# The ring of gathered rows cut into sixteen parts of two rows in place of eight parts of four

**Profile.** The page is one execution under the profiler, slowest core; times in us unless marked ns, Lnnn a source line. Parts: engine busy times, 40 slices in busy tenths (PEclk is TensorE's granted clock), DMA queues, the critical chain, the costliest instruction groups (busy, mean ns, idle before and its releaser), DMA issues.

```text
span 10378.0 us, 168450 instructions
## 1 busy us (share of the span) xinstructions
PE 7415.7 (71%) x35104; PEld 6006.9 (58%) x35104; DVE 5945.7 (57%) x23656; ACT 4452.6 (43%) x11010; POOL 7671.3 (74%) x8061
## 2 busy tenths in 40 slices
PE   4577767777677777677776777776777777777776
PEld 3465556555556565565655565655666555656565
DVE  6466555565555665555665555655556655556532
ACT  3344444444444444444444444444444444444442
POOL 5777777777777777777777777777777777777772
PEclk7788888888888877887888888788878888887786
DMA  4444444444444444444444444444444444444431
GB/s 115 104 110 110 110 109 113 109 109 111 109 110 109 110 111 109 111 110 109 110 110 110 110 111 109 111 110 110 111 109 110 110 110 109 111 109 109 110 108 30
DMA packets 493988, 1119.91 MB, mean 108 GB/s; under 512 B 178374, under 2 KB 233609, under 8 KB 492778
## 3 DMA queue, kind: packets, MB, share of 16 engines
q0 software_dynamic: 385680, 1053.68, 38.5%
q1 hardware_dynamic: 107098, 53.74, 2.0%
HBM read 1102.53 MB, written 4.28 MB: 107 GB/s over the span
## 4 chain that ended last, share of the span: by engine, by line
POOL 54%; issue 19%; PE 16%; DMA 3%; DVE 3%; ACT 2%; SPq 1%; POOLq 1%; ACTq 0%; DVEq 0%
POOL ring L558 54%; PE wide L738 8%; PE bank L738 7%; DMA ring<-in_tables,idx 3%; ACT ring L586 1%; SPq L427 1%; PE wide L942 0%; POOLq L554 0%; SPq L424 0%; POOLq L555 0%; DVE sim L1216 0%; DVE fidx L1218 0%; PE wide L867 0%; ACT qT L577 0%; DVE sim L1213 0%
## 5 line engine op out<-in xcount | busy, mean ns | idle before, releaser
L558 POOL DMA_INDIRECT ring<-in_tables,idx x8035 | 7665.3, 954 | 2514.5 <-issue 2441.7
L738 PE MATMUL bank<-ring,ident 128*128 128x256 f32 x16070 | 4384.6, 431 | 1118.2 <-ACT ring L586 1078.2
L586 ACT ACTIVATE ring<-ring,wgt 128x256 f32<-128x256 f32 x8035 | 3399.9, 496 | 4038.2 <-DMA ring<-in_tables,idx 3973.2
L738 PEld LDWEIGHTS bank<-ring,ident 128*128 128x128 f32 x16070 | 3400.6, 217 | 1942.2 <-ACT ring L586 1293.0
L1103 DVE COPY kv<-bank 128x256 f32<-128x256 f32 x512 | 213.8, 422 | 1015.0 <-PE bank L738 1007.0
L577 ACT ACTIVATE att<-wide 128x512 f32<-128x512 f32 (+2 forms) x384 | 232.7, 606 | 971.7 <-PE wide L738 533.7
L1257 DVE TENSOR_TENSOR att<-wide,causal 128x384 f32<-128x384 f32 x256 | 130.9, 553 | 722.4 <-PE wide L738 718.7
L867 PE MATMUL wide<-ident,att 128*128 128x128 f32 x768 | 146.8, 343 | 534.7 <-DVE att L1274 534.1
L738 PE MATMUL wide<-att,in_s 128*128 128x64 f32 (+1 forms) x2560 | 506.0, 401 | 22.1 <-ACT qT L577 22.1
L738 PEld LDWEIGHTS wide<-att,in_s 128*128 128x128 f32 (+1 forms) x2560 | 496.3, 311 | 38.7 <-ACT qT L577 32.6
L1216 DVE TENSOR_TENSOR sim<-sim,bank 128x800 f32<-128x800 f32 x512 | 505.3, 987 | 17.7
(11 more groups left out here) (250 smaller groups left out, 9586.1 us busy)
## 6 DMA issues: line engine op xcount, KB each, us to landing
far<-in_tables SPq DMA_DIRECT2D x20096, 1.0 KB
ring<-in_tables,idx POOLq DMA_INDIRECT x8035
adja<-in_adj SPq DMA_DIRECT2D x32, 256.0 KB
adjc<-in_adj SPq DMA_DIRECT2D x32, 256.0 KB
xa<-in_x SPq DMA_DIRECT2D x32, 128.0 KB
out_x<-res SPq DMA_DIRECT2D x32, 128.0 KB
in_s<-in_inT SPq DMA_DIRECT2D x1, 2336.0 KB
fcd_s<-in_fcdT SPq DMA_DIRECT2D x1, 1024.0 KB
```

The lines of the kernel that those rows point to most:

```text
L558: pool.indirect_dma_start(out=ring[:, n % RING, k, :], out_offset=None, in_=tables, in_offset=bass.IndirectOffsetOnAxis(ap=idx[p][:, t, s: ...
L586: last = act.activation(ring[:, n % RING, k, :], ring[:, n % RING, k, :], ACT.Copy, scale=wgt[p][:, t, s:s + 1])
L738: return pe.matmul(out_, lhsT, rhs, start=start, stop=stop)
```

**Starting point.**

- median of the timed runs: 10,366.99 us
- the profiled execution: 10,379.78 us, its span 10,378.0 us
- mean granted TensorE clock: 0.816
- GpSimd (POOL): 7,671.3 us busy, 74%
- TensorE (PE): 7,415.7 us busy, 71%
- VectorE (DVE): 5,945.7 us busy, 57%
- ScalarE (ACT): 4,452.6 us busy, 43%
- chain that ended last, by engine: POOL 54%, issue 19%, PE 16%, DMA 3%, DVE 3%
- DMA: 108 GB/s on average

**Reference program.**

```python
x = x + gnn0(layernorm(x), adj, nodemask)
# L0_ffn, on xn = layernorm(x): (scores, ind) has 16 entries for each node and head
q = (xn @ Wq).reshape(b, n, 8, 128) * 128 ** -0.5
k = einsum('bnhk,bnhkd->bnhd', scores, keys_table[ind])      # ind: (32, 256, 8, 16)
v = einsum('bnhk,bnhkd->bnhd', scores, values_table[ind])
attn = softmax(causal(einsum('bihd,bjhd->bhij', q, k)))
x = x + (attn @ v) @ Wo
x = x + gnn1(layernorm(x), adj)
x = x + slice_attention_with_hydra(layernorm(x))
```

**Modification.**

`PARTS` is the number of parts of a chunk, `KP = K // PARTS` the rows of a part, `RING` the number of parts in the ring. The ring holds 32 rows before and after (8 x 4, 16 x 2). A chunk is handed on in eight pieces in place of four, and there are 16 `arrived` semaphores in place of 8. The gather turns of ScalarE and TensorE end after every fourth part in place of every second, which is after eight rows in both. GpSimd, ScalarE and TensorE each go through 128 part boundaries a batch in place of 64; all other loops take their bounds from the same constants.

```diff
--- before.py
+++ after.py
@@ -42,9 +42,9 @@
     NKV = NKEYS * NKEYS
     ROW = 2 * D
     CH = T * H
-    PARTS = 4
+    PARTS = 8
     KP = K // PARTS
-    RING = 8
+    RING = 16
     FAR = ((0, 0), (0, 2), (0, 4), (1, 4), (1, 6))
     FAR_K = K - 1
     NFAR = [sum(t == side for side, h in FAR) for t in range(T)]
@@ -593,7 +593,7 @@
                         last = act.activation(far[:, g, :], far[:, g, :], ACT.Copy,
                                               scale=wgt[p][:, t, s:s + 1])
                     last.then_inc(S["part_scaled"], 1)
-                    if n % 2:
+                    if n % 4 == 3:
                         yield
 
             def front(b, p):
```

**Effect.** Change in run time: -0.2%.

The kernel takes 10,344.25 us after the change (median of 19 runs, 10,334.69 to 10,353.86) against 10,365.60 us for the kernel before, now also from 19 runs. The ratio is 0.998 with an interval of 0.9974 to 0.9986: 21 us faster, small but real.

The account below looks back on a forecast made before the run. The prediction took GpSimd's gathers to bound the kernel. From 10,367 us it subtracted 3 for waits for a free part and 1.5 behind the last gather, about 10,362 us, range 10,350 to 10,376.

Parts of the forecast that it names:

- GpSimd's gathers bound the kernel: On GpSimd: 8,035 gathers at about 1.25 us each make some 10,080 of the 10,378 us.
- only the number of gathers counts: On GpSimd: 954 ns a gather and gaps of 0.30 us; the change leaves number, size and 32 rows of lookahead alone.
- a finer part shortens the real waits for the ring: GpSimd waiting for TensorE to free a part: 1 to 2 us less for each few real waits, say 3 us.
- the end gains 1 to 2 us: Behind the last gather: the last part is also shorter, 1 to 2 us less, entered as 1.5.
- more part boundaries cost GpSimd nothing: 2,048 more part boundaries, each a wait and an increment; on GpSimd they hide behind the running gather.
- the way to the slower side: At part boundaries: 0.02 us each, 2,048 more add 41 us, giving 10,408 us; slower by over 0.2% had chance 0.08.

**Why the prediction was wrong.**

**The main cause of the 21 us.** It is the hand-over in steps of two rows from the arriving transfers over ScalarE to TensorE. With only this part put back to four rows, and the ring still freed two rows at a time, the kernel took 10,368.0 us, the time of before; with only the freeing put back, it took 10,347.3. With the finer step TensorE waits less for ScalarE, 0.8 us less at each of five turns near the end, and its idle time ahead of the adds fell from 1,118 to 855 us. Where that became time of the kernel: about 17 us ahead of the last batch (with the last batch alone put back to four rows the kernel took 10,351.4 us beside 10,368.0 for the kernel before), and about 4 in the last batch (10,362.3 us with the finer step there alone, beside 10,366.1, a difference that its interval does not part from zero). The first part came by gathers that VectorE holds up less, as told below; that way is read from traces, and no edit isolated it.

**That GpSimd's gathers bound the kernel** was right for all but the last batch. In 30 of the 32 batches the time is 7,530 gathers at 1.25 us, 9,412.5 us, plus what holds them up and one wait of 9.2 us (6.6 after the change) for the ring. The 30 batches are those between the second and the last, cut at their first gathers.

**That only the number of gathers counts** was the step that failed. The prediction took 954 ns a gather and 0.30 us between two as a fixed price, "some 10,080 of the 10,378 us" that the change leaves alone. What another engine adds to a gather, and that the change could take some of it away, it put at nothing. But behind that mean stand gathers held up by VectorE, by 67 us in all if one adds up what their pitches (start to start) exceed 1.25 us by. An undisturbed gather takes 0.946 us. One that meets a long VectorE instruction with two operands in SBUF ends 0.82 us after that instruction does, up to 0.5 us late; beside the candidate sums, short VectorE additions in a row that add the scores of two half-keys, it is up to 0.87 us late. Which gathers are met depends on when VectorE runs, and the hand-over moves that: the second run of sums for the first half of the nodes starts 0.74 us or more after a gather's start in all 30 batches of the new kernel, and at 0.28 to 0.54 in 29 of them with the hand-over alone put back. In the 30 batches the gathers were held up for 64.0 us before and 38.1 after, and of this difference 21.9 us lie beside the candidate sums (25.9 to 4.0). These are two single executions; over eight traces of the two kernels and their variants, the three with the finer hand-over have 33 to 42 us and the five without it 49 to 64, on average 17.8 us apart. That this sum sets the length of those batches follows from the traces, where nothing but the usual gap and the one wait stands between the gathers. It was not isolated by an edit: moving the sums for the first half of the nodes in the old kernel took the 16.2 us lost beside them down to 3.5 and the whole sum from 64.0 to 52.9, and the kernel took 10,364.5 us against 10,366.1, no clear difference. So the idea that these sums alone carry the gain, 16 us, is refuted, and the loss has to be counted over the whole batch.

**That a finer part shortens the real waits for the ring** was right in mechanism and nearly in size. There are two, and they fell from 8.49 to 6.03 and from 9.50 to 6.86 us, 5.1 us together against the 3 forecast. With space asked for every four rows and the hand-over kept at two they were 7.66 and 8.80 us, 3.6 longer together, beside 3 us in the median (10,347.3 against 10,344.3), which is too little for the runs to resolve.

**That the end gains 1 to 2 us** was mis-sized. The prediction counted one shorter part behind the last gather. But in the last batch the turns of adds and those of the attention follow each other in a fixed order, and each of five turns near the end waits 0.8 us less for ScalarE, not only the last: 4.0 us, beside 3.8 us in the median with the finer step in the last batch alone. In the two traces the batch took 496.5 us from its first gather in place of 504.9. Of these 8.4 us the other half is not accounted for; a part is TensorE's clock, at which 16 adds took 3.69 us (granted 1.00) in two of these turns after the change and 5.27 us or more (granted 0.69 or less) before.

**That more part boundaries cost GpSimd nothing** was right. After the change the gap ahead of a gather that opens a part is 0.305 us on average, and that inside a part 0.305 as well. It was the same before the change. The 0.005 us above 0.30 are in every gap, so the 41 us of the way to the slower side had no ground. The usual pitch did rise, from 1.2505 to 1.2524 us, 13.5 us in the 30 batches, but nearly evenly over all gathers, and it was 1.2510 us in another kernel with as many boundaries and 1.2538 in one whose GpSimd waits at half of them. The number of boundaries does not explain it; what does stays open.

**What to carry to other kernels.**

An engine that is busy back to back is not yet at its floor: compare the mean duration of its instruction with the usual one, because the difference, here 954 against 946 ns over 8,035 gathers, may be what a change elsewhere takes away. A finer hand-over between two engines off the critical path can pay in two ways that the sum of waits for space doesn't show: several turns in a fixed order each start sooner, and the work of a third engine moves against the bottleneck (the second is read from traces here and not isolated). When one splits a buffer into smaller parts, release and hand-over are two changes, and putting back one at a time tells in two runs which of them acts.

**What the hardware showed that was not expected.**

- A gather's indirect DMA on GpSimd that meets a long VectorE instruction with two operands in SBUF ends 0.82 us after that instruction: 79 of 79 in the kernel before, where an undisturbed one takes 0.95 us. With one of two operands in PSUM the instruction held up one gather of 734 by more than 0.05 us, and a reciprocal with one operand, 4.15 us long, none. Two operands are not the only case: the multiplication by one number for each node (L1274), with one tensor operand in SBUF, held up 52 of the 82 gathers that met it, by up to 0.14 us.
- For a run of small additions the loss hangs on where the run meets the gather, and the offset alone does not settle it. In all eight traces a run that starts 0.13 to 0.16 us after a gather's start costs it 0.47 to 0.68 us. With the start at 0.28 to 0.34 us it costs either 0.61 to 0.87 us, as mostly in the kernel before, or 0.05 to 0.08, as in 15 of 18 batches with the hand-over alone put back; which of the two stays open. Yet 24 such additions in a row, 3.05 us, cost the gathers inside them 0.10 and 0.02 us.
- The mean granted clock of TensorE is lower in every kernel that hands over two rows at a time in the 30 batches (0.788, 0.790 and 0.792) than in those with four (0.811 to 0.816), and these kernels are the quicker ones. In those batches, where the gathers of GpSimd set the time, the clock was not what limited them.
